# Cross-attention and feed-forward kernel: GpSimd places decay tiles three slots ahead, and the first slots are reordered

**Profile.** The page is one execution under the profiler, slowest core; times in us unless marked ns, Lnnn a source line. Parts: engine busy times, 40 slices in busy tenths (PEclk is TensorE's granted clock), DMA queues, the critical chain, the costliest instruction groups (busy, mean ns, idle before and its releaser), DMA issues.

```text
span 129.4 us, 3316 instructions
## 1 busy us (share of the span) xinstructions
PE 106.5 (82%) x1111; PEld 76.6 (59%) x1111; DVE 95.6 (74%) x294; ACT 73.8 (57%) x173; POOL 71.7 (55%) x149
## 2 busy tenths in 40 slices
PE   4869997896674879779999994899699779788961
PEld 4757876583251334538586681866667559686950
DVE  5674592299988988883999893799599779854541
ACT  3023548684839375487967806854692783747120
POOL 5594378006888886877656880895771433450000
PEclk9986999999999558999999999999999999999997
DMA  3672256210176664653939278165835100100101
GB/s 95 163 209 71 42 177 148 52 33 8 23 150 119 136 122 73 137 100 72 182 79 200 23 144 157 46 99 105 174 60 108 41 0 5 41 23 17 43 3 41
DMA packets 12992, 11.38 MB, mean 88 GB/s; under 512 B 2080, under 2 KB 11440, under 8 KB 12976
## 3 DMA queue, kind: packets, MB, share of 16 engines
q0 software_dynamic: 1728, 6.29, 26.3%
q1 hardware_dynamic: 10112, 4.53, 13.7%
q10 hardware_dynamic: 1136, 0.35, 1.2%
HBM read 8.94 MB, written 1.25 MB: 79 GB/s over the span
## 4 chain that ended last, share of the span: by engine, by line
PE 32%; POOL 21%; issue 19%; DVE 10%; DMA 9%; ACT 4%; SPq 1%; POOLq 0%; DVEq 0%; ACTq 0%
PE pF L452 9%; POOL maxb L992 7%; POOL rs_hx L1014 5%; PE pF L363 4%; DMA maxb<-running_max 4%; PE pS L378 3%; DVE h L863 3%; DMA bias_in<-in_L_xattn_fgate_b 3%; DMA running_max<-max_row 3%; POOL maxb L997 3%; PE pF L431 2%; POOL x2p L1025 2%; PE pG L340 2%; POOL vals L982 2%; ACT h L635 2%
## 5 line engine op out<-in xcount | busy, mean ns | idle before, releaser
L452 PE MATMUL pF<-h,w 128*128 128x256 f16 x256 | 30.3, 273 | 0.0
L863 DVE SCALAR_TENSOR_TENSOR h<-pF,h 128x512 f16<-128x512 f32 x32 | 21.1, 682 | 11.6 <-ACT h L635 11.6
L452 PEld LDWEIGHTS pF<-h,w 128*128 128x128 f16 x256 | 24.6, 98 | 2.7
L635 ACT ACTIVATE h<-pF 128x512 f16<-128x512 f32 x32 | 18.0, 591 | 9.1 <-PE pF L452 9.1
L600 ACT ACTIVATE dmat<-maxb 128x1024 f32<-128x1024 f32 x12 | 12.7, 1059 | 18.3 <-DMA maxb<-running_max 18.2
L776 DVE SCALAR_TENSOR_TENSOR cmat<-pS,dmat 128x1024 f32<-128x1024 f32 x15 | 18.3, 1217 | 4.9 <-PE pS L378 4.9
L378 PE MATMUL pS<-q_heads,qcT 64*128 64x512 f32 x64 | 19.0, 672 | 0.5 <-DVE cmat L776 0.5
L1025 POOL TENSOR_TENSOR x2p<-x,x2p 128x128 f16<-128x128 f32 x16 | 7.4, 464 | 18.5 <-ACT x2p L621 17.4
L992 POOL TENSOR_SCALAR_AFFINE_SELECT maxb<-aT 128x1024 f32<-128x1024 f32 x12 | 13.3, 1106 | 0.6 <-ACT em L566 0.6
L997 POOL DMA_DIRECT2D maxb<-running_max x12 | 11.4, 953 | 3.6 <-POOL maxb L992 3.6
L1014 POOL TENSOR_TENSOR rs_hx<-ve_hx,minus_half 128x2 f32<-128x2 f32 (+1 forms) x17 | 12.3, 724 | 1.4
(11 more groups left out here) (124 smaller groups left out, 206.9 us busy)
## 6 DMA issues: line engine op xcount, KB each, us to landing
maxb<-running_max POOLq DMA_DIRECT2D x12, 512.0 KB, 5.1
out<-outb SPq DMA_DIRECT2D x8, 128.0 KB, 1.9
xs<-in_x SPq DMA_DIRECT2D x3, 256.0 KB, 7.1
cs_in<-in_ctx SPq DMA_DIRECT2D x3, 256.0 KB, 7.6
q_heads<-qcT SPq DMA_DIRECT2D x24, 32.0 KB, 2.4
xs<-in_x SPq DMA_DIRECT2D x2, 128.0 KB, 3.2
cs_in<-in_ctx ACTq DMA_DIRECT2D x1, 256.0 KB, 3.6
k_in<-in_L_ffn_k SPq DMA_DIRECT2D x1, 256.0 KB, 3.7
```

The costliest lines, as they stand in the source:

```text
L452: last = pe.matmul(bank[:, u], w1[:, k, columns], h1[:, k, part], start=(k == 0 and part == 0), stop=(k == FT - 1 and part == 1))
L635: act.activation(hidden(f, m, 0), ffn_place(f, m), ACT.Relu).then_inc(ffn_high, 1)
L863: dve.scalar_tensor_tensor(out=hidden(f, m, 1), in0=ffn_place(f, m), scalar=0.0, in1=hidden(f, m, 0), op0=ALU.max, op1=ALU.subtract).then_ ...
```

**Old kernel.**

| what | before |
| --- | --- |
| time, median of 2 runs | 130.38 us (130.11 to 130.65) |
| the profiled execution's own time | 131.13 us |
| its span in the trace | 129.4 us |
| PE busy | 106.5 us (82%) |
| DVE busy | 95.6 us (74%) |
| ACT busy | 73.8 us (57%) |
| POOL busy | 71.7 us (55%) |
| chain that ended last | PE 32%, POOL 21%, issue 19%, DVE 10%, DMA 9%, ACT 4% |
| ACT idle before the 12 `dmat<-maxb` (L600), until the DMA | 18.3 us |
| `maxb` DMA, issue to landing, median | 5.1 us |

**Task.**

```python
def _mlstm_cell(q, k, v, igate_w, igate_b, fgate_w, fgate_b, ln_scale):   # vmapped over the 16 sequences
    ifg = jnp.concatenate([q, k, v], axis=-1)
    ig = (ifg @ igate_w.T + igate_b).T
    fg = (ifg @ fgate_w.T + fgate_b).T
    log_f = jax.nn.log_sigmoid(fg)
    cs = jnp.cumsum(log_f, axis=1)
    log_D = jnp.where(mask, cs[:, :, None] - cs[:, None, :], -jnp.inf) + ig[:, None, :]
    max_log_D = jnp.max(log_D, axis=-1, keepdims=True)
    D_mat = jnp.exp(log_D - max_log_D)
    C = (jnp.einsum('hsd,htd->hst', qh, kh) / np.sqrt(DH)) * D_mat
    normalizer = jnp.maximum(jnp.abs(C.sum(axis=-1, keepdims=True)), jnp.exp(-max_log_D))
    h = jnp.einsum('hst,htd->hsd', C / (normalizer + EPS), vh)
    h = h.transpose(1, 0, 2).reshape(Slen, D)
    return layernorm(h) * ln_scale

x = x + mlstm(layernorm(x), ctx, ctx)
h = layernorm(x)
h = s0 * (concat([h, -h]) @ where(k0, 1, -1));  h = relu(h) * 2      # 256 -> 512
h = s1 * (h @ where(k1, 1, -1));                h = relu(h) * 2      # 512 -> 512
x = x + s2 * (h @ where(k2, 1, -1))                                  # 512 -> 128
```

**Change tried.** GpSimd places `maxb` three slots ahead in place of two. It computes the low parts of `x2` (`x2_take_low`) one slot later in its list, at the head of the slot. The statistics and the reciprocal deviations (`rs_q`) of the last group's queries are computed in the ramp and in slot 0, not one per slot, and their tiles hold all 16 sequences. SyncE stores the maxima of a group before it spreads that group's query heads, and each group's store has a semaphore of its own. On TensorE, `gates(1)` moves from before slot 0 to behind `scores(1)`, the spreading of maxima 2 and 3 moves from the ends of slots 0 and 1 to the middles of slots 1 and 2, `turn_am(1)` moves from slot 2 to the end of slot 1, and slots 3 to 5 get five extra 128x128 products each (`keep_busy`). ScalarE's list follows: `gate_logs(1)` and `gate_out(1)` are in slot 1, and the conversion of the `w1` weights starts one slot later.

```diff
--- before.py
+++ after.py
@@ -32,6 +32,7 @@
 EPS = 1e-6
 LOWEST = -3.0e38
 DIRECT = GB
+LEAD = 3
 NEVER = 1e30
 QK_SCALE = 1.0 / DH ** 0.5
 X2_SCALE = 2.0 ** 12
@@ -106,10 +107,10 @@
 
         vals = sb("vals", [128, 2, GB, NH, VW])
         xn = sb("xn", [128, 2 * GB, D])
-        st_q = sb("st_q", [128, 2 * GB, 6])
-        mv_q = sb("mv_q", [128, 2 * GB, 2])
-        ve_q = sb("ve_q", [128, 2 * GB])
-        rs_q = sb("rs_q", [128, 2 * GB])
+        st_q = sb("st_q", [128, B, 6])
+        mv_q = sb("mv_q", [128, B, 2])
+        ve_q = sb("ve_q", [128, B])
+        rs_q = sb("rs_q", [128, B])
         qcT = sb("qcT", [128, 2, GB, 2, S])
         q_heads = sb("q_heads", [128, 2, GB, NH // 2, S])
         f_neg = sb("f_neg", [128, S])
@@ -189,7 +190,7 @@
         a_taken = sem("a_taken")
         am_turned = sem("am_turned")
         am_ready = sem("am_ready")
-        max_stored = sem("max_stored")
+        max_stored = [sem(f"max_stored{g}") for g in range(NG)]
         max_spread = [[sem(f"max_spread{p}{j}") for j in range(GB)] for p in range(2)]
         heads_spread = [sem(f"heads_spread{p}") for p in range(2)]
         scores_ready = sem("scores_ready")
@@ -288,7 +289,7 @@
 
             def store_max(g):
                 sp.wait_ge(max_ready, g + 1)
-                sp.dma_start(running_max[g], max_row[:, g % 2, :]).then_inc(max_stored, 16)
+                sp.dma_start(running_max[g], max_row[:, g % 2, :]).then_inc(max_stored[g], 16)
 
             spread_heads(0)
             load_x(3)
@@ -296,8 +297,8 @@
             for k_dram, k_in in ((k0, k0_in), (k1, k1_in), (k2, k2_in)):
                 sp.dma_start(k_in[:, :, :], k_dram.rearrange("(c p) n -> p c n", p=128)).then_inc(ffnw_loaded, 16)
             for g in range(1, NG):
+                store_max(g)
                 spread_heads(g)
-                store_max(g)
             for f in range(NF):
                 store(sp, f)
             for p in range(2):
@@ -495,7 +496,6 @@
             pe.wait_ge(xn_ready, 2 * GB)
             pe.wait_ge(turned_out, 1)
             turn_xn(GB, GB, pO)
-            gates(1)
             for n in range(SLOTS):
                 g, k = divmod(n, GB)
                 prepare = n < B and g + 1 < NG
@@ -504,7 +504,9 @@
                     gates(g + 1)
                 if 0 < n < B:
                     scores(n)
-                if prepare and (k == 1 and g > 0 or n == 2):
+                if n == 1:
+                    gates(1)
+                if prepare and k == 1 and g > 0:
                     turn_am(g + 1)
                 if k == 3 and g + 2 < NG:
                     turn_late_ctx(g + 2)
@@ -516,14 +518,19 @@
                     turn_late_xn(g + 2)
                 for f, m in early:
                     ffn(f, m)
+                if 2 <= n + 1 < DIRECT:
+                    spread_never(n + 1)
+                    spread_max(n + 1, 0)
+                    spread_max(n + 1, 1)
                 if 0 <= n - 1 < B:
                     turn_o(n - 1)
                 for f, m in late:
                     ffn(f, m)
-                if n + 2 < DIRECT:
-                    spread_never(n + 2)
-                    spread_max(n + 2, 0)
-                    spread_max(n + 2, 1)
+                if n == 1:
+                    turn_am(1)
+                if 3 <= n <= FFN_LAG:
+                    pe.wait_ge(exp_ready, DIRECT)
+                    keep_busy(5)
 
         @block.scalar
         def _(act):
@@ -570,7 +577,8 @@
                 act.wait_ge(am_turned, g + 1)
                 if g >= 2:
                     act.wait_ge(o_read, GB * (g - 1))
-                    act.wait_ge(placed, GB * (g - 2))
+                    if GB * (g - 1) > DIRECT:
+                        act.wait_ge(placed, GB * (g - 1) - DIRECT)
                 else:
                     act.wait_ge(exp_ready, 2)
                 act.activation(aT[:, g % 2].rearrange("p j h -> p (j h)"), pG[:, 2], ACT.Copy, scale=-1.0)
@@ -652,7 +660,6 @@
             decay(0)
             act.wait_ge(am_turned, 1)
             take_m(0)
-            turn_out(5, qcT[:, 1, :, 0], pO[:, :])
             for n in range(SLOTS):
                 g, k = divmod(n, GB)
                 prepare = n < B and g + 1 < NG
@@ -661,6 +668,8 @@
                     high(f, m)
                 if prepare and k == 0 and n > 0:
                     gate_logs(g + 1)
+                if n == 1:
+                    gate_logs(1)
                 if prepare and k == 1 and g > 0:
                     gate_out(g + 1)
                 if 0 <= n - 1 < B:
@@ -668,20 +677,20 @@
                 if k == 3 and g + 2 < NG:
                     turn_out_late(g + 2)
                     turn_out(2 * g + 7, qcT[:, g % 2, :, 0], pG[:, :])
-                if n == 2:
-                    gate_out(1)
                 if (n - FFN_LAG) % FG == 0 and 0 <= n - FFN_LAG < B:
                     take_x2T((n - FFN_LAG) // FG)
                 decay(n + 1)
+                if n == 0:
+                    turn_out(5, qcT[:, 1, :, 0], pO[:, :])
+                if n == 1:
+                    gate_out(1)
                 for f, m in early:
                     high(f, m)
                 if 0 <= n - 3 < B:
                     norm_x(n - 3)
                     x2_take_high(n - 3)
-                if n == 0:
-                    gate_logs(1)
-                if n < FT:
-                    ffn_weights_1(n)
+                if 1 <= n <= FT:
+                    ffn_weights_1(n - 1)
 
         @block.vector
         def _(dve):
@@ -704,15 +713,13 @@
                     dve.wait_ge(x0_loaded[n // 2], 16)
                 elif n % GB == 0:
                     dve.wait_ge(x_loaded[n // GB], 16)
-                return mark(dve.bn_stats(st_q[:, n % (2 * GB)], xs[:, n]))
+                return mark(dve.bn_stats(st_q[:, n], xs[:, n]))
 
             def q_moments(n, stats):
                 if n >= B:
                     return
                 dve.wait_ge(dve_own, stats)
-                if n >= 2 * GB:
-                    dve.wait_ge(q_rstd, n - 2 * GB + 1)
-                dve.bn_aggr(mv_q[:, n % (2 * GB)], st_q[:, n % (2 * GB)]).then_inc(q_stats, 1)
+                dve.bn_aggr(mv_q[:, n], st_q[:, n]).then_inc(q_stats, 1)
 
             def q_span(first, count):
 
@@ -730,7 +737,7 @@
                 if n >= 2 * GB and n % GB == 0:
                     dve.wait_ge(turned, 3 if n // GB == 2 else 5)
                 e = n % (2 * GB)
-                dve.tensor_scalar(xn[:, e], xs[:, n], mv_q[:, e, 0:1], rs_q[:, e:e + 1],
+                dve.tensor_scalar(xn[:, e], xs[:, n], mv_q[:, n, 0:1], rs_q[:, n:n + 1],
                                   ALU.subtract, ALU.mult).then_inc(xn_ready, 1)
 
             def norm_group(g):
@@ -754,7 +761,7 @@
                 if g == 2:
                     dve.wait_ge(direct_spread, 2 * DIRECT)
                 if g == 3:
-                    dve.wait_ge(max_stored, 16)
+                    dve.wait_ge(max_stored[1], 16)
                 dve.tensor_tensor_scan(max_row[:, g % 2], a_row[:, :], a_row[:, :], LOWEST,
                                        ALU.max, ALU.max).then_inc(max_ready, 1)
                 dve.wait_ge(max_ready, g + 1)
@@ -917,11 +924,11 @@
                     make_c(n)
                 if n == 0:
                     q_span(2 * GB, GB)
+                    q_span(3 * GB, GB)
                 if n == 1:
                     gate_scans(1)
                 if prepare and k == 0 and n > 0:
                     gate_scans(g + 1)
-                q_at = q_statistics(n + 3 * GB)
                 if behind:
                     at = normalizer_1(n - 1)
                 if n >= 2:
@@ -939,7 +946,6 @@
                 if behind:
                     head_out(n - 1, at)
                     at = h_statistics(n - 1)
-                q_moments(n + 3 * GB, q_at)
                 if behind:
                     h_moments(n - 1, at)
                 for f, m in early:
@@ -963,10 +969,8 @@
             def q_scale(n, count=1):
                 if n >= B:
                     return
-                e = n % (2 * GB)
+                e = n
                 pool.wait_ge(q_stats, n + count)
-                if n >= 2 * GB:
-                    pool.wait_ge(xn_ready, n + count - 2 * GB)
                 step(pool.tensor_scalar(ve_q[:, e:e + count], mv_q[:, e:e + count, 1], LN_EPS, None, ALU.add))
                 pool.tensor_tensor(rs_q[:, e:e + count], ve_q[:, e:e + count],
                                    minus_half[:, 0:1].broadcast_to([128, count]), ALU.pow).then_inc(q_rstd, count)
@@ -993,7 +997,7 @@
                                    compare_op=ALU.is_ge, fill=NEVER, base=0, pattern=[[0, NH], [1, S]],
                                    channel_multiplier=-1).then_inc(placed, 1)
                 pool.wait_ge(placed, n - DIRECT + 1)
-                pool.wait_ge(max_stored, 16 * g)
+                pool.wait_ge(max_stored[g], 16)
```

(8 more changed lines are left out.)

**Effect.** The kernel now needs 6.6% more time.

| what | before | after |
| --- | --- | --- |
| time, median | 130.53 us (10 runs) | 139.69 us (11 runs) |
| ratio to before, 95% interval | 1 | 1.066 [1.061, 1.072] |
| the profiled execution's own time, its span | 131.13, 129.4 us | 139.19, 137.5 us |
| PE busy | 106.5 us (82%) | 111.0 us (81%) |
| DVE busy | 95.6 us (74%) | 95.5 us (69%) |

The change made the kernel slower by 6.6%, and did what it was made for: ScalarE never waited for a `maxb` DMA again. No engine has much more to do (TensorE has 4.5 us more; the extra products alone took 2.16, 1.28 and 2.26 us), and the clock was no lower on the mean. So the time went into waits.

What follows compares the result with a forecast made beforehand. The prediction took the late decay tile to bound the kernel, with TensorE the bound in the slots afterwards. It summed 130.4 - 4.5 (ramp) - 1.5 (slots and maxima) + 0.5 (extra products) = 124.9 us, range 121.0 to 128.8 us.

Steps and rivals of the forecast that it cites:

- the low parts come later: In GpSimd's list: part of the way to about 128.5 us, with no size of its own in the sum.
- the strongest way to the other side: Earlier gate waits and later low parts keep or lengthen slots; some 2 us survive, about 128.5 us; no separate chance.
- The rival named in the prediction: GpSimd waits for a group's gates one slot earlier, ahead of the scaling VectorE needs; about 128.5 us; no separate chance.
- The ramp: Before the slots: with scores 1 first, the tile of sequence 4 comes at about 34.0, 4.5 us earlier.
- The slots: Eleven slots up to the last tile: 0.1 to 0.2 us saved in each, 1.5 us with the maxima's share.
- the 5.0 that the prediction had taken for the least: In the slots TensorE, 8.98 of 10 us busy, lets a slot shrink to about 5.0 us at best.
- the next bound: In the slots VectorE, 8.44 of 10 us busy, and its chains of short steps stand close behind TensorE.
- The query scaling: In GpSimd's slots: it loses about 0.8 us per slot of query scaling.
- The maxima stored ahead: The last group's maxima store, 3.44 us behind the heads' transfers: some 1.7 us back, within the slots' 1.5 us.
- The extra products: On TensorE: cost 15 x 0.11 = 1.7 us, mostly idle time, sparing some low clock; counted as 0.5 us against.

**Why the prediction was wrong.**

The prediction was 124.9 us, and the time was 139.69 us, where the kernel before takes 130.53.

**The main cause.** GpSimd's subtraction that makes the low part of `x2` (0.43 us) was moved behind the scaling of the normalizations in its list. With that subtraction put back alone, the changed kernel took 123.74 us, not 139.69; with that subtraction moved alone, the kernel before took 141.79 us, not 130.96. The move closed a loop through three engines: the scaling waits for VectorE's statistics of the attention output, these for TensorE's turn of that output, this stands in TensorE's list behind the turn of `x2` and the early feed-forward product, and the turn of `x2` waits for the low part, which now stands behind the scaling. In the changed kernel one period was 5.39 us in a slot with the shorter feed-forward product and 5.99 in one with the longer, 11.38 us for two slots, where two slots took 11.35 on the mean. In the kernel before with that subtraction moved alone, two slots of the loop are the same 11.38. GpSimd's waits for the statistics rose from 2.2 to 30.9 us, VectorE's for the turned output from 5.0 to 15.5, and TensorE's for the low part from 6.9 to 14.3. The Trainium skill, "PSUM — Partial Sum Buffer", section "Engine vs sequencer instructions", says that the queues of ScalarE, VectorE and GpSimd are strictly first in, first out, and that matmuls start in program order. The trace agrees: the low part that ran at 105.48 us had its input from 101.53, and waited behind a scaling whose input came only after 103.76.

**The step that failed.** The prediction named "the low parts come later" in half a sentence, as part of the strongest way to the other side, priced at 128.5 us in all, and put it at nothing in the sum. Measured, that term is 16.0 us in the changed kernel (139.69 - 123.74). I followed the low part's input (ScalarE's high part comes late, GpSimd idled 17.4 us for it before) and not what it now stood behind, nor who waits for it. By the lists, in the kernel before TensorE's turn of `x2` in a slot used the low part of the slot before, which stood ahead of that slot's scaling; the same round of steps then had two slots to go in. The move leaves it one. That the order on TensorE is part of it, and not only a low part that is ready later, shows in the run with the low parts left late and the turn of `x2` put behind the turn of the attention output: 133.31 us, 6.4 less, although the turn of `x2` itself came later in the list. So 6.4 of the 16.0 us are shown to hang on that order. The other 9.6 went only when the subtraction was put back; partly they are TensorE's wait for the turned `x2` in the new order (6.1 us in 8 waits), and how the rest divides between the later low part and the loop stays open.

**The stage that should have been looked at.** Of 8.1 us of lost span 5.44 came after the product of sequence 15, where the change has nothing left but this move: no placing, no gates, no products. The kernel before took 26.95 us there, the changed one 32.39, and the one with the low parts back 26.79. Of these 5.44 us, 2.87 were lost up to the last turn of an attention output, as far as the loop runs: it started 7.98 us after the product of sequence 15 (113.09 - 105.11), for 5.11 before (107.56 - 102.45). The other 2.57 came behind it, where only low parts, turns of `x2` and feed-forward products are left.

**The rival named in the prediction: GpSimd waits for the gates of a group one slot earlier.** It is real and was not what happened. Placing three slots ahead alone, in the kernel before, cost 4.78 us up to the product of sequence 4, as GpSimd stood 9.51 us at the gates with the first scaling behind it, and won 4.03 us between the products of sequences 8 and 15; in all 129.97 us, ratio 0.995 [0.990, 1.000]. In the changed kernel the gates come earlier, and that wait is 4.37 us, with the first scaling at 29.45 in place of 34.87. With the lead and the reordered first slots together (and the low parts back) the product of sequence 4 starts at 39.66 us, against 45.33 with the lead alone. The reordering was not run without the lead, so its own worth is not shown.

**The ramp: 4.5 us were expected for the tile of sequence 4.** The placing came 5.54 us earlier (26.41 for 31.95), its `dmat` 3.19 us (35.29 for 38.48), but the product of sequence 4 only 0.63 us (39.92 for 40.55), after VectorE had waited 1.03 us for TensorE's scores. The scores started at 38.64, behind the next group's gates, which ran at a lower clock (0.66 from 35 to 40 us), and behind extra products that took 2.16 us there. Without these products the scores came at 37.69 and the product at 39.38, so they are not all of it; that kernel, which also had the low parts back, still won only 1.17 us there. The term was sized by the tile alone, and the tile was no longer what came last.

**The slots: 0.1 to 0.2 us each were expected.** With the low parts back, the eleven slots from product 4 to 15 took 55.95 us (22.33 + 33.62) for 61.90 before, 0.54 us per slot. Nearly all of this is the lead: from 8 to 15 the stretch fell from 37.74 us to 33.71 with the placing three ahead alone, and to 33.62 in the changed kernel with the low parts back. The seven slots there took 4.80 us each, below the 5.0 that the prediction had taken for the least. VectorE, which I had taken for the next bound at 8.44 of 10 us, was 9.38 busy from 90 to 100 us and TensorE 9.29: neither had been at its limit. What the sum missed is where a late tile goes on to: in the kernel before, the last tile's 2.64 us of waiting put off ScalarE's high part behind it (101.02), GpSimd's low part (101.40, after 3.80 us idle) and TensorE's turn of `x2` (101.97, after 0.78). So without the move the total would have been right to 1.2 us by two errors that cancel: about 0.9 us in place of 4.5 up to the product of sequence 4, and 6.0 in place of 1.5 in the slots. That would have been luck. The query scaling that GpSimd was to lose, 0.8 us per slot, stood only in slots 0 to 3 of its list; its busy time fell by 2.4 us in all (8.2 to 5.8).

**The maxima stored ahead: 1.7 us were expected, inside the 1.5 of the slots.** The kernel before did not have this to give. These are SyncE's rows in the timeline of the kernel before, and the scan that makes the last group's maxima in its chain:

```profile
59.70 5.54 SPq L286 DMA_DIRECT2D q_heads<-qcT  x8
67.14 0.33 SPq L291 DMA_DIRECT2D running_max<-max_row  x1
```

```profile
66.68 0.45 DVE max_row L758
```

SyncE had issued the heads by 65.24 us and waited; the store went out at 67.14, right as the scan ended at 67.13. So the store waited for the scan and not for the heads' issues, and the rows of the kernel before could have said it. Whether the heads' last transfers lengthened the store's 3.44 us on the way no run isolates. In the changed kernel, with the stores ahead of the heads, the three took 1.6 to 4.3 us from issue to landing (median 3.9), where they took 1.6 to 3.7 before (median 1.8), so nothing was won. The placing alone, without this reordering, already gave nearly all of the gain between 8 and 15.

**The extra products: 0.5 us against were expected, after a cost of 15 x 0.11 = 1.7 us.** The cost was counted from a row of eight instructions in 0.89 us, but each product is two instructions, so by that row 15 products are 30 x 0.11 = 3.3 us. Measured, they took 4.68 us with the low parts back (2.12, 1.28 and 1.28) and 5.70 in the changed kernel. End to end, with the low parts back, it was 123.74 us with them and 125.12 without, with intervals that overlap: no cost that can be told, and by the traces a stretch from 45 to 50 us at clock 1.00 that stood at 0.50 without them.

**What to carry to other kernels.**

When a step moves in an in-order list, write down what it now stands behind, what that waits for, and who waits for the moved step; if the line comes back to the same engine within one slot, the slot has become a loop, and its period is the sum of all its pieces, whatever the engines' busy shares say. Ask this even of a 0.43 us instruction whose own input comes late: in this kernel such a place was worth 16 us and hid a gain of 5%. A deeper lead in one list can lose at its start what it wins later, if what it waits for does not come earlier too: here it lost 4.78 us in the ramp and won 4.03 in the slots.

**What the runs showed of the hardware that was not expected.**

In several traces the granted clock was low in a stretch behind one in which TensorE had been idle for about half of the time. In the changed kernel it was busy for 2.61 of 5 us from 30 to 35 us, and the clock from 35 to 40 was 0.66; in the kernel before, 2.80 of 5 from 40 to 45 us, and 0.55 from 45 to 50. With the low parts back and without the extra products it was busy for 2.23 of 5 us from 40 to 45 us, and the clock from 45 to 50 was 0.50, which is 1.2 GHz, the lower of the two levels; with them it was 4.07 of 5 busy, and the clock stayed at 1.00. The products are not free where the clock is already low: five of them (ten instructions in the trace) took 2.16 us in such a stretch of the changed kernel, and 1.28 us a slot later at full clock:

```profile
34.83 2.16 PE L460 MATMUL pF<-ident 128*128 128x128 f32 x10
...
41.11 1.28 PE L460 MATMUL pF<-ident 128*128 128x128 f32 x10
```
